# An interaction tower with its first layer in two parts, more folds on GpSimd and a new plan of the engines' work

**Profiler page.** One profiled execution on the slowest core, in us unless ns is written; L12 is line 12 of the kernel. 1 busy time (PEld: TensorE's weight loads), 2 busy tenths in 40 slices (PEclk: granted clock), 3 DMA queues, 4 the chain that ended last, 5 costly groups with the idle time before them and its releaser, 6 DMA issues. The chain is left out here.

```text
span 1175.3 us, 22395 instructions
## 1 busy us (share of the span) xinstructions
PE 1158.4 (99%) x5490; PEld 419.4 (36%) x5490; DVE 1073.1 (91%) x964; ACT 1040.1 (88%) x8077; POOL 743.8 (63%) x803
## 2 busy tenths in 40 slices
PE   8999999999999999999999999999998999999999
PEld 3333333333333333333333333333333333333333
DVE  8599999999999999999999998999998988989970
ACT  7399989998599999999689999999988989999651
POOL 6666676567767667657767867686677576526410
PEclk9999999999999999999999999999999999999999
DMA  4243323232222232224222222222322222111100
GB/s 120 52 131 98 80 74 79 66 77 73 70 72 54 57 74 67 63 77 136 72 70 64 52 69 64 73 72 66 76 65 65 57 64 60 59 46 54 56 10 1
DMA packets 50867, 80.31 MB, mean 68 GB/s; under 512 B 13816, under 2 KB 14072, under 8 KB 50480
## 3 DMA queue, kind: packets, MB, share of 16 engines
q1 hardware_dynamic: 31016, 58.65, 16.5%
q0 software_dynamic: 19712, 20.22, 9.8%
q10 hardware_dynamic: 8, 0.01, 0.0%
HBM read 78.82 MB, written 0.01 MB: 67 GB/s over the span
## 5 line engine op out<-in xcount | busy, mean ns | idle before, releaser
L543 ACT ACTIVATE prods<-prods 128x64 f32<-128x64 f32 x3952 | 945.0, 250 | 45.2 <-DVE prods L675 43.8
L543 ACT ACTIVATION_READ_ACCUMULATOR prods<-prods 128x1 f32 x3952 | 776.9, 197 | 0.0
L675 DVE TENSOR_TENSOR prods<-ring,kept 128x1024 f32<-128x1024 f32 x428 | 494.6, 1216 | 31.7 <-PE ring L787 31.7
L452 POOL DMA_INDIRECT stage<-tbl,idx x384 | 362.5, 944 | 195.3 <-issue 164.3
L675 DVE TENSOR_TENSOR prods<-ring,emb 128x1024 f32<-128x1024 f32 x372 | 429.8, 1216 | 32.2 <-PE ring L781 31.1
L786 PE MATMUL ring<-raw,emb 64*128 64x512 f32 x856 | 420.7, 614 | 0.8
L787 PE MATMUL ring<-raw,emb 64*128 64x512 f32 x856 | 421.3, 615 | 0.0
L780 PE MATMUL ring<-emb,raw 64*128 64x512 f32 x744 | 367.0, 615 | 3.7 <-ACT emb L505 1.5
L781 PE MATMUL ring<-emb,raw 64*128 64x512 f32 x744 | 367.6, 616 | 0.0
L452 POOL DMA_INDIRECT kept<-tbl,idx x232 | 219.4, 946 | 120.1 <-issue 91.1
L786 PEld LDWEIGHTS ring<-raw,emb 64*128 64x128 f32 x856 | 142.3, 186 | 240.4 <-issue 122.9
(11 more groups left out here) (55 smaller groups left out, 316.6 us busy)
## 6 DMA issues: line engine op xcount, KB each, us to landing
raw<-param_b SPq DMA_DIRECT2D x200, 256.0 KB, 2.7
stage<-tbl,idx POOLq DMA_INDIRECT x384
kept<-tbl,idx POOLq DMA_INDIRECT x232, 2.6
W<-W1g SPq DMA_DIRECT2D x2, 1792.0 KB, 8.4
prods<-tbl SPq DMA_DIRECT2D x6, 224.0 KB
W<-W2t SPq DMA_DIRECT2D x1, 512.0 KB
idx<-ids_t SPq DMA_DIRECT2D x1, 240.0 KB, 5.7
prods<-tbl SPq DMA_DIRECT2D x6, 26.0 KB
```

The costliest lines, as they stand in the source:

```text
L452: pool.indirect_dma_start(to[:, t, E * (f % 2) : E * (f % 2) + E], None, tables[f], bass.IndirectOffsetOnAxis(ap=idx[:, c, f, t : t + 1], ...
L543: op = act.activation(part, part, ACT.Copy, accum_out=sums[:, t, at : at + 1])
L675: dve.tensor_tensor(prods[:, PROD_AT[n], :, :], ring[:, n % RING, :, :], by, ALU.mult).then_inc(prod_done, 1)
```

**Starting point.**

| what | before |
|---|---|
| median of 3 runs | 1176.39 us (1175.95 to 1176.73) |
| profiled execution, its time | 1177.09 us |
| profiled execution, its span | 1175.3 us |
| TensorE matmul busy | 1158.4 us (99%) |
| VectorE busy | 1073.1 us (91%) |
| ScalarE busy | 1040.1 us (88%) |
| GpSimd busy | 743.8 us (63%) |
| granted TensorE clock, mean | 0.999 |

**Reference program.**

```python
e = jnp.stack([tbl_0[ids[:, 0]], ..., tbl_39[ids[:, 39]]], axis=1)   # 2048 x 40 x 64
p = e[:, rowidx]                                    # 780 pairs, first field
q = e[:, colidx]                                    # second field
z = jnp.einsum('bie,fie,bif->bi', p, param, q)      # param: 64 x 780 x 64
h = jnp.concatenate([z, dense_ctx], axis=1)
h = jnp.maximum(h @ W_top1 + b_top1, 0.0)
h = jnp.maximum(h @ W_top2 + b_top2, 0.0)
y = h @ W_top3
```

**Modification.** Each of the 12 rows (128 outputs) of the first layer that are done within the stream of units is cut into two pieces, groups 0 to 3 and groups 4 to 6, with units of the stream between them; the products themselves are the same. In all chunks, and not in the first alone, GpSimd issues the first indirect DMA of a duo and only then waits for the gathers of the duo before. There are 19 places for products where there were 17, and 14 for embeddings where there were 18. All the plans are new. By the strings, units summed by ScalarE go from 247 to 248, by VectorE from 121 to 106, by GpSimd from 60 to 74 (37 folds for 30); 93 batches are summed by TensorE in both.

```diff
--- before.py
+++ after.py
@@ -52,64 +52,64 @@
 
 
 ORDER = (
-    "f f aaad adaa ddad f f aada f adda f adaa f f aada f adda f aaad f adda f adpp adaa f "
-    "f aaad f aada f adaa aada f f f aada f daad aada f f daaa f adpp adaa f f aapp f f",
-    "f f aaad daad aaaa f f appa dada ddaa ppaa ddda f ddda adda aadd f adda adaa f adaa f f ddaa aada "
-    "dppa adaa f aaad f aapp f f adaa f aaad f adaa daad f f aaad f aapp f dada f appa f f",
-    "f f daaa aadd f aada ppda f ddaa daaa ppaa dddd f ppaa aada ddad f f addd adaa aada adda ppaa appa f "
-    "aaaa aaad f f aaad f appa f aapp f aaaa ddaa f f f f f ddaa aadd f adad f aapp f f",
-    "aaad f aaad adda aapp f f f aada f adad adad f aapp adad f ddad aaaa adda adda f aapp aadd aadd f "
-    "adpp aapp f aaaa f aaaa f appa f ppaa f pppp f aapp ppaa f f aapp f f f f adpp adaa f",
+    "f f aaaa adaa aada f f ddad f adda f adaa f f aada f adda f adaa f aaad f adpp f adaa "
+    "f aaad f aada f aaaa aada f f f aaad f aada aapp f f dppa f f adpp f adaa aapp f f",
+    "f f adaa daad f aaaa f appa dada ddaa f ppaa ddda ppda dppa f aadd addd adaa f adaa f ppaa appa f "
+    "aaaa adad aapp f f adaa f f aaad f aaad f dapp f ddaa f aaad f f aadd dada f aada f f",
+    "f f aadd daaa aaaa f ppda f dppa daaa ppaa dppd f ppaa ddad aada addd f adaa f aada adda ddaa appa f "
+    "aaaa aaad f appa aaad f f f aapp f aaaa ppaa f f f f f ppaa f adad aadd f aapp f f",
+    "aaad f aaaa adda f aapp f f aada f adad adad f aapp adad f ddad aaaa adda appa f aapp aadd adpp f "
+    "aadd aapp f aaaa f aapp appa f daaa f f pppp f aapp ddaa aapp f f f f f f aaaa ppaa f",
 )
 
 PE_PLAN = (
     "dd..d.d...ds..dbsbb.....d......d........s...d...s....d...s.....d...s.....d...s...s....d....s...d...."
-    ".s...d.....s........s...d.........s...d...s....t...s.......s...d........s.....s....s...d.....s......"
-    ".d.....s....s........s...t....d...d...s...d...s....d...sd.....sd.....sd.....sd.....d...d...s...t...s"
-    "....d...l.....d...l......d...l.....st.....d...l.....s...d....l.....s.....s.....sd.....l........d...t"
-    "...l....s...s....d....s.....s.......s.....d...s...........d...s....s......s...t....d...sd.....d...s."
-    "..d...s....sd.....sd.....sd.....d....d...s...d....d...s...t....d....l.....d...l.....s...t...l.....d."
-    "..s.....sd.....l.....d....l........l.....s.....d...t...s...l.....sd.....s......s........s.....d....."
-    "..s....s...d...s.....s...s....t.....d...sd.....d...s...d...sd.....sd.....d...s..d....d...d...d...s.."
-    ".d...s....st.....d...s...l.......s.....l.....d...st.....l.......d...l.....s.....l.....d...l.....s..."
-    "t...d...l.....s.....s.....d...s.....d...s......s........s.......d....t...s.....s.....s.....s.....s.."
-    "...s......"
+    ".s...d.....s........s...d.....s...t....d...s......s........s...d.........s....s....s...d.....s...t.."
+    "..d.....s....s........s....s...d...d...sd.....d....d...s.....sd.....sd.....sd.....d...s...d....t...s"
+    "...d....l.......s...l.....d...d...l......s...l.....d...t...d...l.....s...l.....sd.....l.....s...l..."
+    "..d....s.....st.....d...s.....l.....s.....sd.....s...l.....s...d...l....s...t...s.....s...d...d...d."
+    "..sd.....d...sd.....sd.....sd.....sd.....t...d...s...l.....s...l.....d....d...l.....s.....l.....d..."
+    "d...t....sd.....l.....s...l.....d....l......s...l.....d...l.....s...d...t..s....l.....s.....s.....sd"
+    ".....l.....s.....s.....sd.....s.....st.....s...d...d...d...s...d...sd.....sd.....d...s...d.....d...s"
+    "...d....d...s...sd.....t...s...d...l.....s...l.....d...t...l.....s...l.....d...l.....s.....l.....d.."
+    ".l.....s...l.....sd.....t...s.....d...l.....s...d...l.....s.....s.....s...l....d...t...s.....s.....s"
+    ".....s.....s.....s...."
 )
 
 DVE_PLAN = (
     "...........................r......r.......r........r........r...r........r........r........r........"
-    "r............r......r.......r.......r...........r.....r....r........r............r....r........r...."
-    ".........r......r.......r.....r.....r.....r...........r......r.......rrrr........rrrr.........rrrr.."
-    "...r........rrrr.....r.......rr...............r.....rr..............r....r...r.............r........"
-    ".......r..............r....r......r..........r........r......r..............r............r.........."
-    "r...........rrrr........rrrr.....r......rrrr.............r.....rrrr.........rr......................"
-    "..r........r...............................r....r...........r...r............r........r......r.....r"
-    "........r...............r......r....r........r...rrrr............rr........r.....rr..........rrrr..."
-    ".......rr........rr.....r..........................................................................."
-    ".............r......r"
+    "r........r..........r......r........r............r....r....r........r............r....r........r...."
+    "r.........r......................r.....r........r..........r.......rr.......r...r...........rr......"
+    "r...r..............rr.....r...r.....r.....rr.....r...r..............r.............r..........r.....r"
+    "........r......r....r...........r............r........r.....r.....r.....r...........r...rr.....r...r"
+    "............rr..........r...............r.....rr.....r...r.........rr......r...r........rr.....r...."
+    "....r....r..................................................r............r......r.....r........r...."
+    ".......r..........r...r........r......rr.....r...r...........rr.....r...r........rr..........r......"
+    "..rr.....r...r..........................r.....................r...r................................."
+    "......"
 )
 
 ACT_PLAN = (
-    "xxxxxxxrxrrxrrrxrrrxrrxrrrxrrzrxrrxrrrxrrrrxrrrxrrrxrrrzrxrrrrrrrxrrrxrrrrrrrxrxrxrzrxrxxzxrxrrxrxrx"
-    "rrxrrxrrxrxrrrxrxrrxrrxrxrrrxrrxrrxrrrzrxrrxrrxrxrxrrrrxrrrrrrrxrrrrxrzrrrrxrxrrxrxrrxrzxxrxrrxrxrrx"
-    "rxrrxrxrrxrxrrrxrrxrrxrxrrrxrrrxrxrrxrrxrrzrxrxrrxrrxrrrrrrrxrrrrrxrzrrrrxrxrrxrxrrxxrxzrrxrxrxrxrxr"
-    "rxrrxrrxrrrxrrrrrxxrxrrrxrxrrrxrzrrxrxrrxrrxrxrxrrrrrxrrxrrrrrrrrxrxzrrrrrr"
+    "xxxxxxxrxrrxrrrxrrrxrrxrrrxrrzrxrrxrrrxrrrrrxrrxrxrrrrrrzrxrrrrrrrxrrxrxrrrrrrrzxxrxrrxrxrzxrxrrxrxr"
+    "rxrxrrxrrrrrxrxrxrrrrrxrxrxrxrrrrrxrxzrrrrrxrrxrrrxrxrrrxrrrrxrrrxrzxrrxrrxrrxrxrxrxrxrxzxrxrrxrxrxr"
+    "rrrrrxrxrxrrrrrxrxrxrxrxrrrrrrxrxrrrrzrxrxrrxrrxrxrrrxrrrrrxrxrrrrrxzrrrxrrxrxrxrrxxrxzrrxrrxrxrrxrx"
+    "rrxrrxrxrrrrrxrxrxrrrrrxrxrrrzrrxrxrrrrrxrrxrxrrxrrxrrxrrxrrrrrxrxrxrzrrrrrr"
 )
 
 POOL_PLAN = (
-    "gggggggggggggggfggggggggfggfggggfgfgggggggfggfgggggfggfgggfggfgfggggfgfgggfgfgggggfgggfggggfgggfgfff"
-    "fffffff"
+    "gggggggggggggggfgggggggffggffgggggfgfgffgggfgfggfggggfgggggggggffgfffgggggfgggfggffgggfggfgggfggggfg"
+    "gfgffgffffffff"
 )
 
 SLOT_PLAN = (
-    "ghijklmnopqabcdefghijklmnopqbjklmdaenopqhcbademjflnabchqgdaflnmibchqjkgdilmnfobdgjkqpilbdfmoegbilpqa"
-    "debalpqicmoabdelhpacmoqnbdachpljmqhjlpnkbhjmqdfklnpcgbhdfkqminpfkmqgebfinpdomqbefiagnmdoafgibjedmnoa"
-    "lfbdejcamnogihbdflkmacejnpohbacejqfhnoplgkmibdjfaceqhnobpdgklmijhnfoaceqbdpklgijmcafhnoeqbpdckgijlme"
-    "hnoafbdpqcgikmjlnoeahfcgiqdbaenoplkmbdiqcgjaenohlfpbdiqkmehnocagjlpehmnfbacgoidqfhmnjklcgdpioqbeacjk"
-    "lhfnbeoqgmiacjkdpfhlnbeomqgiafhlpckjnafhblmqdoikejgpacfblhndomiqegjpfkacbnlomqhdegjpibacfknmhloqdjeg"
-    "bpafkicndegjmlohqbdegjnpahlmofekgjnpicefkoqhlbdcefiamnpgaefijlkgmnpobqaefihgjkldbmnopcqaefdjklihbnac"
-    "pqgefhikldjmabcnpofqhikgeldjghikamnfqdejlpboghikacmdejfqnlpbohkgiacdmejlbnpfqghkoicmadejlbnpgfhqcimo"
-    "kaejnpdlbhqgcimofaejkndlpbghqciaefjmboghpkncdiefjmlboqcknpagdibjlmhefocqkanpbdijgfehlmocqaknpbdijefg"
+    "ghijklmnopqrsabcdefghijklmnopqrhijksablmnocfdijksepgrcfnoaqmegpsdhcfnrjbkoegpsalmbjnrdifkalpseqgdfir"
+    "mhbjegqskcdlpibhjmroecdklgnqpjmoriahejmopcfdahirksejmoblgqahirpncafghqkdsinprjbelmafdhkqocginpsjrafl"
+    "mdhkbeqgijnpsocaflrdhkmjibegqnspdflroachbegidkmjlqonpsbegfiarlcdkhmjqonpscdlrebafigkhqsmdjlaberfognk"
+    "hmqsdjlpacbigknoferjhpmqsgknodefjrlpbiacgknshmpqdefojrabcilsghmpqkdneabjrfoclsighmpqnkabejdcforlismq"
+    "abkngejflorchimqspabkndlefgjorimqdklncshgpaimorefbqjdnklcsmhgpeabfjqorikdnclmgpikorasbhdecgimfplkjoa"
+    "sqndajkofpgribmlsheqfgprncdfgpraobjmqkicdfnlagprshcikqejmoagbchisdfejkqnlagmopbchirqdefsnaglmjkopbhi"
+    "defscnajkmorglbhipdqeacjnfskmdipqolrgcjfknshbedimplaqcfgjonrkhesalmpbidoqcfgjnramehksbilpdonrcfqgehk"
+    "mjailobsfqpncdeghkramibsjfnpqloahkrcdebsgfnmaloqihjpkbdesralfgmncoqkhijpsbderalckoqfmnghijpbdesaclrf"
 )
 
 
@@ -178,14 +178,14 @@
 SUM_PLACES = 2
 
 RING = 3
-PRODS = 17
+PRODS = 19
 PAIR = 2
 FOLDS = 5
 DENSE_BATCH = 44
 RAW = 4
 STAGE = 4
 ZS = 9
-PLACES = 18
+PLACES = 14
 
 
 BY = "".join(x.by for x in CHUNKS)
@@ -198,7 +198,7 @@
     return NU * c + BATCH * CHUNKS[c].at["samples", i] + t
 
 
-LAYERS = [("h1", n, groups) for n in range(H1 // P) for groups in (range(NG),)]
+LAYERS = [("h1", n, groups) for n in range(H1 // P) for groups in (range(4), range(4, NG),)]
```

(2 more changed lines are left out.)

**Effect.** New time over old: 0.9966, so close to no change.

| what | before | after |
|---|---|---|
| median of 9 runs | 1176.68 us (1175.08 to 1178.43) | 1173.20 us (1170.86 to 1174.34) |
| ratio | 1 | 0.9966, 95% interval 0.9955 to 0.9976 |
| span of the profiled execution | 1175.3 us | 1172.1 us |
| VectorE busy | 1073.1 us | 1057.3 us |
| GpSimd busy | 743.8 us | 782.5 us |

What follows compares the result with a forecast made beforehand. The prediction took TensorE and VectorE to limit each other through three ring buffers, VectorE fuller early and TensorE short in 900-1050 us. Its sum was 1176.4 - 17 - 6 + 8 = 1161 us, range 1151 to 1174.

Steps and rivals of the forecast that it cites:

- 23 us for fewer reductions and split rows: On VectorE: 17 us saved by 15 fewer reductions, plus 6 us less waiting behind first-layer rows cut into pieces.
- a set-off against the added folds: On GpSimd: earlier first issue shortens waits for landed gathers (24.1 us), against about 40 us for seven more folds.
- 15 reductions fewer are 17 us less: On VectorE: reductions fall from 121 to 106, each step about 1.15 us, so 17 us less.
- The 6 us for split rows: At first-layer rows: the ring covers the shorter pieces, so VectorE waits less; 34 us at most, 6 taken.
- The 8 us taken off for lateness on GpSimd: Gathers and folds at times later, fewer embedding places, VectorE time freed where TensorE leads: 8 us of gain lost.
- The feared other side: Added folds delay gathers; TensorE stands still some 7 us in each chunk, giving 1184 us; chance of slower 0.09.

**Why the prediction was right in its direction and wrong in its size.**

The prediction said 1161 us, 15 us faster; the kernel took 1173.2, 3.5 us faster. The direction and VectorE's lost work (15.8 us for 17) were read rightly. What failed is the price, 23 us for fewer reductions and split rows: all new plans together gave 7 us, in the kernel with its late fold mended.

**The main cause of the measured gain** is the smallest line of the diff: GpSimd issues the first gather of a duo before it waits for the last duo's gathers. By itself, in the kernel before, it gave 0.55%, 6.5 us (ratio 0.9945, 0.9928 to 0.9962; 1168.0 us). The prediction named it only as a set-off against the added folds, and judged it by the waits for landed gathers, 24.1 us for the kept fields. With the first issue alone brought forward that row stayed at 24.5 us; what fell is GpSimd's idle time put down to issuing, from 255 to 199 us. It takes about 1 us off each duo of gathers (11.88 to 10.90 us), and two standstills of TensorE for late gathers, 4.04 and 1.35 us, are gone. With the old wait put back, the kernel after took 1217.7 us, 45 us more: the new plan, with its seven more folds, doesn't hold without it.

**The term that failed is "15 reductions fewer are 17 us less".** With 15 reductions cut short and nothing else changed the kernel before gained 1.9 us; with all 121 cut short, some 115 us of VectorE's time, 2.8 us (ratio 0.9976), and VectorE's waits for TensorE rose from 63 to 175 us. The prediction multiplied an engine's saved time by one because the engine idled nothing in 60 to 150 us. But from the 26th unit to the last TensorE's own steps fill 1020 to 1032 of 1067 us (an estimate from its start-to-start times), so TensorE had little to gain from a faster VectorE; and the plan places reductions where VectorE would wait for TensorE in any case: at one first-layer row, four reductions cut from 4.59 to 0.59 us made the wait behind them grow from 0.68 to 4.69 us. Halving TensorE's sums, 80 us less for it, gave nothing measurable either (0.9990, 0.9974 to 1.0006), of which a lower clock can explain at most 18 us. With both made lighter the gain was 0.38%; with the earlier first issue as well, 2.6%. So VectorE, TensorE and GpSimd held the time between them, and less work on VectorE or on TensorE alone gave next to nothing. ScalarE, busy 90.00 of the 90 us in 60 to 150 us, was made lighter in no run; its part stays open. So does what 15 reductions are worth once the first issue is early.

**The 6 us for split rows** came from a wait of 2.85 us behind a whole row, times twelve rows, 34 us at most. That wait was one of the two longest. Behind all twelve rows VectorE waited 12.4 us, since ten of them had four reductions in front and cost 0.60 to 0.80 us each. In the kernel after it waited 12.5 us behind the 24 pieces, so nothing was saved there; what the split allowed is that 36 reductions cover the rows in place of 44. It has a price at TensorE: from unit to unit a whole row took 7.2 us, its two pieces 4.69 and 3.73 with a unit of 0.86 in one of them, and with one more entry and exit that is near 0.4 us more a row and 5 us in all twelve. With the rows split in the kernel before, the second pieces three units later and the reductions left where they were, the kernel took 0.9990 (0.9980 to 1.0000) of the time before: no gain that counts.

**The 8 us taken off for lateness on GpSimd** was right in kind, and it was one event. Early in the fourth chunk the plan put four duos of gathers ahead of a fold, and TensorE, with a turn of sums next in its order, stood 7.95 us for it and lost 1.8 us more at a lower clock. With that fold one duo earlier the kernel took 1163.98 us, 0.9883 of the time before, 9 to 10 us less than the kernel after. That this lies near the forecast 1161 us is luck: half of the gain is then the first issue, for which the sum had no term of its own. The feared other side, GpSimd so late that the kernel gets slower, is real too: the kernel after did so with the old wait put back. (The 1184 us given for that side aren't quite the sum of its terms: 1176.4 - 23 + 28 is 1181.)

**How the parts add up.** The first issue alone is minus 0.55%, 6.5 us. From there to the kernel after with that fold in time it is minus another 0.62% (0.9883 against 0.9945), 7.3 us: new plans, fewer reductions, more folds, split rows and other places together, where the prediction had taken 23 for the reductions and the split. The late fold is plus 0.83%, 9.8 us, near the 8 taken off. The sum is minus 0.34%. The 0.62% isn't shared out further: reductions and split were worth little when tried alone in the old plan (0.16% and 0.10%), and the number of places wasn't tried alone. TensorE's stream of units is 6.1 us of this shorter (1059.4 to 1053.2 us): its own steps grew by 3 us, the late starts of units fell from 19.9 to 14.2 us and its gaps from 2.0 to 0.8, and the rest is spread over many steps that come nearer their shortest.

**Reading busy shares.** The Trainium skill, Perfetto Trace Analysis, section "Identifying the Most-Contended Engine", takes the engine with the highest occupancy as the one to optimize first, and calls occupancy a fair measure of how close GpSimd is to its roofline. For TensorE it warns that matmul busy time is no such measure. By that rule GpSimd, 63% busy here, would be left for last; this case's runs differ, and they decide. Its first issue brought forward gave 0.55%, cutting all of VectorE's reductions short 0.24%. The gaps of 0.30 us between gathers and of 2.20 and 2.67 us at the two duos looked at don't count as busy, and yet they are part of the cycle that the other engines wait for.

**What to carry to other kernels.**

Where several engines are each 85 to 99% busy and coupled by a few buffers, take an engine's saved time as gain only after asking what the next engine would do with it; a cheap test is to cut the work of the engine to almost nothing and see what the whole returns. Before a wait seen once is multiplied by the number of places, read it at all of them. Judge an issuing engine by its cycle, the time from one unit of its work to the next, waits for landing included, and not by its busy share. And look in a new plan for single long standstills: one fold in the wrong place cost here more than two thirds of what all else had gained.

**What the runs showed that was not expected.**

- After TensorE had stood still for 7.95 us, its granted clock fell: a pass of a unit then took 0.86 us (948.03 to 948.89 us), twice the 0.43 us of before the standstill, which is its lower level, 1.2 GHz. The turn and the three passes behind it took 3.74 us (946.00 to 949.74 us); in the kernel with the fold earlier they took 1.98 (938.42 to 940.40 us). So 1.8 us was lost beyond the standstill.
- With TensorE made lighter the granted clock of the run was 0.985, with both engines lighter 0.975, against 0.999 in the kernel before: pauses of TensorE came with a lower clock. The traces have 35.4, 58.5 and 3.4 us at the lower level, so at most half of that (18, 29 and 2 us) is lost to it, of 80 and 195 us of work taken away.
- A switch of TensorE between units and other matmuls costs about 0.1 us each way: successive passes of units start 0.43 us apart, the first ones around an insertion 0.52 to 0.53.
